# Sixteen 32x32 parts for the shifted sums of a deformable convolution, slot maps built in pairs, the middle row of offsets fourth

## The diff under test

1. `accumulate` uses sixteen 32x32 parts of the array instead of four of 64x64: 16 matmuls of 32x32 for each of the 50 products. Each covers one chunk of at most 256 columns where it was two chunks in one matmul of 512. The result lies in another order of chunks, so `pw2` is loaded in another order (16 DMAs instead of 8).
2. Only rows inside the image are multiplied and summed (`inside`): 224, 240, 256, 240 and 224 of 256 pixels for by = 0, 1, 2, 3 and 4. The padded `vpad` becomes `values_x` without padding. Slot 0 is summed over all 256 columns, so DVE zeroes two rows of the first two ring buffers beforehand (`ring_zero`).
3. `build_slots` builds a pair of slots in one call: first the upper half of one and the lower half of the other (`add_halves`, stage 0), then it waits for these (`slot_half`), then the remaining halves. Both slots are announced together. Two groups are built before the first product is summed, and group k+2 is built after the four sums of group k. The wait for `folded` is for all slots of the pair at once.
4. The order of the rows is (0, 4, 1, 2, 3) instead of (0, 4, 1, 3, 2). POOL makes the three folds of the middle row in one run of nine instructions, and then the two of by = 3. The fold buffers move, and the check `over` on ACT comes after the last x hats.
5. `warm_up(6, 0)` ahead of the first sum is gone, and so is POOL's memset of the padding.

```diff
-        RING, SLOTS, ROW, LEAD = len(ring), 25, 5, 2
+        RING, SLOTS, ROW = len(ring), 25, 5
+        GROUPS = [(s, s + 1) for s in range(0, 24, 2)] + [(24,)]
-        ROWS = (0, 4, 1, 3, 2)
+        ROWS = (0, 4, 1, 2, 3)
-        folds = [cut(10752 + c * 2304, 2304) for c in range(4)] + [turns[:, 0:2304]]
+        folds = [cut(10752 + c * 2304, 2304) for c in range(3)] + [turns[:, 0:2304], cut(17664, 2304)]
         def folded_of(row, dx):
-            return (None, 3 + dx, 6 + dx, 10 + 2 * dx, 17 + 3 * dx)[row] + 1
+            return (None, 4 + dx, 7 + dx, 12 + 3 * dx, 20 + 2 * dx)[row]
+        def inside(by):
+            y0 = max(0, 2 - by) * HW
+            return y0, PX - abs(by - 2) * HW, (by - 2) * HW
...
# SP
-            for half in range(2):
-                for c4 in range(2):
-                    for sh in range(2):
...
+            for j in range(4):
+                for i in range(4):
+                    p, row = 32 * j + 8 * i, 8 * i + chunk_of(i, j)
+                    sp.dma_start(raw2[p:p + 8, :], dram(pw2, row * 128, [(2 * 128, 2), (0, 4), (1, 128)])
+                                 ).then_inc(sem("raw2_in"), 16)
...
# POOL
-            pool.wait_ge(sem("over"), 1)
             pool.wait_ge(sem("hats_x"), 3)
             pool.wait_ge(sem("masked"), 7)
             fold_rows(3)
             pool.wait_ge(sem("hats_y"), 9)
+            mask_hats(1, 1)
+            pool.wait_ge(sem("masked"), 8)
+            pool.wait_ge(sem("over"), 1)
+            fold_rows(4, 5, 6)
             mask_hats(2, 1)
-            pool.wait_ge(sem("masked"), 8)
-            fold_rows(4, 5)
-            mask_hats(1, 1)
             pool.wait_ge(sem("masked"), 9)
-            fold_rows(6, 7, 8)
+            fold_rows(7, 8)
...
# DVE
+            for hh in range(2):
+                dve.memset(view(ring[hh], 0, [(PX, 4), (1, 2 * HW)]), 0.0).then_inc(sem("ring_zero"), 1)
...
-                    dve.tensor_tensor(out=view(ring[m % RING], 0, [(512, 2), (PX, 2), (1, PX)]),
-                                      in0=view(vpad, 2 * hh * 320 + by * HW, [(4 * 320, 2), (320, 2), (1, PX)]),
-                                      in1=view(slot(p), 0, [(0, 2), (0, 2), (1, PX)]), op=ALU.mult).then_inc(sem("window_prod"), 1)
+                    dve.tensor_tensor(out=view(ring[m % RING], y0, [(512, 2), (PX, 2), (1, n)]),
+                                      in0=view(values_x, 2 * hh * PX + y0 + dy, [(4 * PX, 2), (PX, 2), (1, n)]),
+                                      in1=view(slot(p), y0, [(0, 2), (0, 2), (1, n)]), op=ALU.mult).then_inc(sem("window_prod"), 1)
...
# PE, accumulate
-                for i in range(2):
-                    for j in range(2):
-                        ins = pe.matmul(view(bank(2 * i + hh), 0, [(1, 512)], 64 * j, 64),
-                                        view(w, 64 * i, [(1, 64)], 64 * i, 64),
-                                        view(ring[(2 * p + hh) % RING], 512 * (i ^ j), [(1, 512)], 64 * i, 64),
-                                        start=(p == 0), stop=(p == SLOTS - 1))
+                y0, n, _ = inside(ROWS[p // ROW]) if p else (0, PX, 0)
+                for j in range(4):
+                    for i in range(4):
+                        ins = pe.matmul(view(bank(i), hh * PX + y0, [(1, n)], 32 * j, 32),
+                                        view(w, 32 * i, [(1, 32)], 32 * i, 32),
+                                        view(ring[(2 * p + hh) % RING], PX * (i ^ j) + y0, [(1, n)], 32 * i, 32),
+                                        start=(p == 0 and hh == 0), stop=(p == SLOTS - 1 and hh == 1))
...
+            def add_halves(group, stage):
+                for n in range(TAPS):
+                    for s, i in zip(group, (stage, 1 - stage)):
+                        for sw in (i == 1, i == 0):
+                            if n < len(terms(s, sw)):
+                                ins = add_term(s, i, sw, n, stage == 0)
+                return ins
+            def build_slots(k):
+                group = GROUPS[k]
+                for s in group:
+                    row, dx = divmod(s, ROW)
+                    if s == 0:
+                        pe.wait_ge(sem("fold_first"), 1)
+                    elif row and dx < 3:
+                        pe.wait_ge(sem("folded"), folded_of(row, dx))
+                add_halves(group, 0).then_inc(sem("slot_half"), 1)
+                pe.wait_ge(sem("slot_half"), k + 1)
+                add_halves(group, 1).then_inc(sem("slot_ready"), len(group))
...
-            for t in range(-1, LEAD):
-                build_slots(t)
+            build_slots(0)
+            build_slots(1)
             pe.wait_ge(sem("maps_turned"), 16)
-            warm_up(6, 0)
-            for p in range(SLOTS):
-                accumulate(p, 0)
...
-                if p + LEAD < SLOTS:
-                    build_slots(p + LEAD)
-                accumulate(p, 1)
+            pe.wait_ge(sem("ring_zero"), 2)
+            for k, group in enumerate(GROUPS):
+                for p in group:
+                    accumulate(p, 0)
+                    accumulate(p, 1)
...
+                if k + 2 < len(GROUPS):
+                    build_slots(k + 2)
```

More of the change, by code:

```diff
@@ L142, in bass_preact_convs @@
         omX = cut(0, 32 * PX)
-        vpad = cut(8192, 2560)
+        values_x = cut(8192, FULL)
         hx = cut(20992, 3 * TAPS * PX)
@@ L207, in slot, with chunk_of @@
             return view(ps, (4 + s % 4) * 512, [(1, PX)], p0, n)
+        def chunk_of(i, j):
+            return 4 * ((i ^ j) // 2) + (i ^ j) % 2
         def terms(s, swapped):
@@ L372, in slow_vector @@
             dve.wait_ge(sem("slow_copied"), HW)
-            for half in (0, 64):
-                dve.tensor_scalar(ps[half:half + 64, half * 16:half * 16 + 1024], acc[half:half + 64, 0:1024], 1.0, None,
-                                  ALU.mult)
-                ins = dve.tensor_scalar(ps[half:half + 64, 1024 - half * 16:2048 - half * 16],
-                                        acc[64 - half:128 - half, 1024:2048], 1.0, None, ALU.mult)
+            for i in range(4):
+                for j in range(4):
+                    ins = dve.tensor_scalar(view(ps, i * 512, [(PX, 2), (1, PX)], 32 * j, 32),
+                                            view(acc, chunk_of(i, j) * PX, [(2 * PX, 2), (1, PX)], 32 * i, 32), 1.0, None,
+                                            ALU.mult)
             ins.then_inc(sem("window_sum"), 1)
@@ L554, in _ @@
             last.then_inc(sem("k1_maps"), 1)
-            pool.wait_ge(sem("raw2_in"), 128)
+            pool.wait_ge(sem("raw2_in"), 256)
             pool.tensor_tensor(out=view(k2, 0, [(4, 128), (1, 4)]), in0=view(raw2, 0, [(1, 128), (0, 4)]),
@@ L582, in _ @@
             pool.tensor_copy(ident16, ident).then_inc(sem("graph_ready"), 1)
-            pool.wait_ge(sem("x1_ready"), 8)
-            pool.memset(view(vpad, 0, [(320, 8), (288, 2), (1, 2 * HW)]), 0.0).then_inc(sem("vpad_zero"), 1)
             pool.wait_ge(sem("xhat1"), 4)
@@ L812, in _ @@
             row_y(1, below, above)
-            act.activation(beyond[:, 0:W], sizes_y, ACT.Relu, bias=minus_one[:, :],
-                           accum_out=over[:, 0:1]).then_inc(sem("over"), 1)
             act.wait_ge(sem("maps_turned"), 16)
@@ L817, in _ @@
             rest_of_x(1)
+            act.activation(beyond[:, 0:W], sizes_y, ACT.Relu, bias=minus_one[:, :],
+                           accum_out=over[:, 0:1]).then_inc(sem("over"), 1)
             act.wait_ge(sem("hats_x"), 3)
@@ L1095, in turn_values @@
                 dve.wait_ge(sem("value_bias"), 2 + 2 * (nq // 2))
-                dve.transpose(cols(vpad, 2 * HW, 20 * HW, nq), to_rows_in(omN[1], nq)).then_inc(sem("v0_ready"), 1)
-            dve.wait_ge(sem("vpad_zero"), 1)
+                dve.transpose(cols(values_x, 0, PX, nq), to_rows_in(omN[1], nq)).then_inc(sem("v0_ready"), 1)
             turn_values(0)
@@ L1494, in add_term @@
                                  view(folds[f % len(folds)], col * PX, [(1, PX)], 64 * i, 64),
-                                 start=(n == 0 and (i == 0 or other == 0)),
-                                 stop=(n == mine - 1 and (i == 1 or other == 0)))
-            def build_slots(t):
-                if t + 1 == 0:
-                    pe.wait_ge(sem("fold_first"), 1)
-                elif t + 1 < SLOTS and t + 1 >= ROW and (t + 1) % ROW < 3:
-                    row, dx = divmod(t + 1, ROW)
-                    pe.wait_ge(sem("folded"), folded_of(row, dx))
-                upper = [terms(t + 1, sw) if t + 1 < SLOTS else [] for sw in (False, True)]
-                lower = [terms(t, sw) if t >= 0 else [] for sw in (False, True)]
-                last = {}
-                if t >= 0:
-                    pe.wait_ge(sem("slot_half"), t + 1)
-                for n in range(max(len(l) for l in upper + lower)):
-                    for s, i, l, sw in ((t + 1, 0, upper, False), (t + 1, 0, upper, True), (t, 1, lower, True),
```

(11 more changed lines are left out.)

14 lines of the change are left out of this document (8 added, 6 removed).

## The program it belongs to

```python
om_in = depthwise3x3(x, dw_w) + dw_b
om = om_in @ om_w.T + om_b               # per pixel and group g of 8: 27 maps
off, mask = om[..., :2*K], om[..., 2*K:] # K = 9 taps: dy, dx offsets; one mask
py = y + base_y[k] + off[..., 0]         # base -1, 0, 1
px = x + base_x[k] + off[..., 1]
# bilinear sample of value = x @ vp_w.T + vp_b at (py, px); outside the image it is 0
out = einsum('nhwgk,nhwgkc->nhwgc', mask, sampled) @ op_w.T
```

## The kernel as it stood

| | |
|---|---|
| median of 3 runs | 317.4 us |
| profiled execution, its own time | 314.93 us |
| its span, first to last instruction | 313.2 us |
| PE busy | 283.4 us, 90% |
| DVE busy | 268.6 us, 86% |
| ACT busy | 159.1 us, 51% |
| POOL busy | 124.0 us, 40% |

### Profiler output for the unedited kernel

One profiled execution on the slowest core, in us unless ns is written; L12 is line 12 of the kernel. 1 busy time (PEld: TensorE's weight loads), 2 busy tenths in 40 slices (PEclk: granted clock), 3 DMA queues, 4 the chain that ended last, 5 costly groups with the idle time before them and its releaser, 6 DMA issues.

```text
span 313.2 us, 6081 instructions
## 1 busy us (share of the span) xinstructions
PE 283.4 (90%) x2294; PEld 174.7 (56%) x2294; DVE 268.6 (86%) x383; ACT 159.1 (51%) x294; POOL 124.0 (40%) x170
## 2 busy tenths in 40 slices
PE   7898999489699999999999999479999999998995
PEld 7447989227554445567785644363433334357662
DVE  8878998997975699999988666984999999999763
ACT  1395322014341999930000003697889888899221
POOL 8302999973800689799996007000000000000000
PEclk9999999889999999999999999979999999999999
DMA  3512110000000000000000000353000000000003
GB/s 103 152 40 62 33 39 0 2 0 0 3 0 0 0 1 2 2 0 2 3 2 0 2 1 0 134 137 137 1 0 0 0 0 0 0 0 2 2 2 134
DMA packets 6639, 7.83 MB, mean 25 GB/s; under 512 B 2261, under 2 KB 4821, under 8 KB 6613
## 3 DMA queue, kind: packets, MB, share of 16 engines
q1 hardware_dynamic: 6148, 6.86, 7.1%
q10 hardware_dynamic: 464, 0.62, 0.6%
HBM read 4.33 MB, written 2.10 MB: 21 GB/s over the span
## 4 chain that ended last, share of the span: by engine, by line
PE 69%; issue 10%; DVE 10%; ACT 8%; ACTq 1%; DMA 1%; DVEq 0%
PE ps L1342 16%; PE ps L1479 15%; PE ps L1597 10%; PE ps L1356 9%; PE ps L1493 6%; PE ps L1377 4%; ACT arena L885 3%; PE ps L1680 3%; ACT arena L868 2%; PE ps L1577 2%; DMA xs<-in_x 1%; ACT arena L677 1%; PE ps L1657 1%; PE ps L1368 1%; PE ps L1423 1%
## 5 line engine op out<-in xcount | busy, mean ns | idle before, releaser
L1597 PE MATMUL ps<-arena 128*128 (+1 forms) x256 | 63.2, 380 | 6.4 <-ACT arena L868 5.0
L868 ACT ACTIVATE arena<-ps 128x2048 f32<-128x2048 f32 x32 | 60.1, 1879 | 8.3 <-PE ps L1597 8.3
L1597 PEld LDWEIGHTS ps<-arena 128*128 (+1 forms) x256 | 24.3, 97 | 40.6 <-issue 14.1
L611 POOL TENSOR_TENSOR arena<-arena 128x768 f32<-128x768 f32 x21 | 40.1, 1938 | 4.8 <-ACT arena L771 4.6
L1240 DVE TENSOR_TENSOR arena<-arena 128x1024 f32 (+3 forms) x34 | 36.6, 1155 | 4.0 <-ACT arena L868 4.0
L1141 DVE TENSOR_TENSOR turns<-arena,ps 128x1024 f32<-128x1024 f32 x30 | 35.2, 1215 | 1.5 <-PE ps L1493 1.5
L1342 PE MATMUL ps<-turns,k 128*128 128x512 f32 x80 | 34.8, 594 | 0.1
L1356 PE MATMUL ps<-arena 64*64 64x240 f32 (+3 forms) x576 | 30.2, 363 | 4.4 <-issue 2.6
L1479 PE MATMUL ps<-turns,shift 64*64 64x512 f32 x200 | 33.5, 592 | 0.0
L1257 DVE TENSOR_TENSOR arena<-arena 128x1024 f32<-128x1024 f32 (+13 forms) x30 | 32.2, 1158 | 0.3
L1356 PEld LDWEIGHTS ps<-arena 64*64 64x64 f32 x576 | 27.8, 178 | 7.8 <-issue 5.1
(11 more groups left out here) (238 smaller groups left out, 516.7 us busy)
## 6 DMA issues: line engine op xcount, KB each, us to landing
scratch_x<-xs SPq DMA_DIRECT2D x4, 256.0 KB
arena<-arena SPq DMA_DIRECT2D x2, 512.0 KB, 3.2
out<-arena SPq DMA_DIRECT2D x4, 256.0 KB, 2.1
xs<-in_x SPq DMA_DIRECT2D x8, 64.0 KB
xs<-in_x ACTq DMA_DIRECT2D x8, 64.0 KB
arena<-in_toep SPq DMA_DIRECT2D x8, 56.0 KB, 2.1
arena<-in_toep SPq DMA_DIRECT2D x1, 320.0 KB, 5.2
raw<-in_pw SPq DMA_DIRECT2D x8, 40.0 KB
```

The costliest lines, as they stand in the source:

```text
L611: pool.tensor_tensor(out=view(folds[i % len(folds)], dx * 3 * PX, [(PX, 3), (1, PX)]), in0=view(hy, (by - dy) * W + (dy * 3 + dx) * PX, [( ...
L868: act.activation(E[k], ps[:, (k % 2) * 2048:(k % 2 + 1) * 2048], ACT.Exp, scale=0.5 / SPLIT ** 2, accum_out=rowsum[:, bass.ds(i, 1)]).then ...
L1597: ins = pe.matmul(bank(b0 + q), w, m[:, bass.ds(i * P + 512 * q, 512)], start=(t == 0), stop=(t == 1 and q > 0))
```

## Timing with the edit

Change in run time: -1.1%.

Four runs of the changed kernel have a median of 312.48 us (312.38 to 314.0), four of the kernel before 317.19 (316.36 to 317.96): ratio 0.9894 [0.9856, 0.9933], 4.7 us. The profiled executions say less: 314.93 us before, 312.52 after. From DVE's first product to its first transpose the stage took 186.38 - 120.80 = 65.58 us and takes 184.03 - 120.56 = 63.47 now; behind it the spans agree (310.8 - 184.03 and 313.2 - 186.38 are both 126.8), and the changed kernel enters it 0.24 us earlier. In the changed kernel sums are L1490, builds L1504, products L1151, the residual matmuls L1563.

A forecast was written before the change was run, and what follows sets the result against it. PE was taken to bound the stage (62 of 67 us in sums and builds), with DVE close behind and POOL's folds setting the end. First transpose 181.3 instead of 186.38: 317.4 - 5.1 = 312.3 us; own range 310.5 to 314.5, 8 in 10: 309.8 to 321.

The forecast's parts named there:

- Part 1: Sums on PE: sixteen parts need two rounds a product, on the mean 0.41 us where it was 0.89.
- I take the array's pace: Step in the sums: sixteen parts run at 0.87 ns a column, instructions arriving fast enough, as a short burst of loads suggested.
- Rival A: Sums: PE cannot start matmuls fast enough for sixteen parts; at 25 ns a pair about 324 us, slower; chance 0.24.
- Rival B: Sums: parts run eight at a time or pairs at 20 ns, 0.65 to 0.8 us a product; 317 us; chance 0.09.
- Part 2: DVE's products, only rows inside the image: 1.06 us for 960 elements, 0.99 for 896; all fifty 52.5 instead of 56.4 us.
- Part 3: Slot builds in pairs on PE: 24.6 us, plus 7.7 for 13 waits (0.3 each) and 25 changes of form (0.15 each).
- Part 4: Row order: POOL's nine folds end at 154.5, PE waits for them; first transpose at 181.3 instead of 186.38, gain 5.1 us.
- Rival C: PE's clock falls to half during its wait of over 4 us before slots 16 and 17; 314.0 us; chance 0.15.
- The total: Whole kernel: median 317.4 less 5.1 gives 312.3 us; chance of the forecast 0.47.

The follow-up runs named there:

- micro: Changed kernel plus eleven strings of matmuls ahead of the first sum; a round of sixteen 32x32 parts took 0.417, 0.614, 1.041 us with 128, 256, 512 columns.
- full_rows: Changed kernel with all 256 pixels multiplied and summed in every slot; stage 64.15 us against 63.47, run 314.93 us, ratio to before 0.9938.
- order_back: Changed kernel with only the row order and POOL's folds put back to the order of before; stage 61.96 us, run 311.76 us, ratio to before 0.9862.
- the three series: Timings of the unedited changed kernel: the first at 312.48 us, then two repeats at 314.9 and 313.19 us; ratios to before 0.9894, 0.9935, 0.9899.
- micro2: Changed kernel plus twelve other strings of matmuls ahead of the first sum; rounds took 0.432 us with eight parts, 0.46 with twelve, 0.828 with 384 columns.
- merged_order: Changed kernel with both products of a slot summed by one matmul set, six ring buffers, order of before; stage 60.26 us, run 310.18 us, ratio 0.9795.
- dve_mask: Against the kernel with merged sums and the order of before: last mask moved from GpSimd to DVE; stage 60.46 us, run 310.49 us, ratio to before 0.9802.

## Looking back

### Why the prediction was right or wrong

- **Part 1, the sums: here the step "I take the array's pace" failed.** A product was priced at 0.41 us, on the strength of a burst of six loads; kept up, a round of sixteen with 256 columns takes 0.614 us, and a product in the kernel 0.65 to 0.67 (a row of L1490 by four, its change of form included). A burst shows how fast parts start when all are free, not how fast they are refilled. Nor did that row carry as much as the prediction took from it: six loads in 0.20 us are 33 ns each, by which sixteen need 0.53 us and do not fit a round of 0.22. The measured 0.65 a product lies far inside the bounds I had put, 0.2 and 1.6 us.
- What it cost: of the 22 sums after 159.4, three groups of four stood on the path, each 0.7 to 0.8 us longer than the 1.9 of the forecast; with builds slightly shorter than forecast, slot 22 begins at 175.78, not 173.6. DVE's last six products took 0.3 us more than forecast (all six have 960 elements, some were taken as 896), and the way from the last of them to the transposes 0.3 us more. First transpose at 184.03, not 181.3: the whole error of 2.7 us. It came 2.4 us earlier than before the change, not 5.1.
- **Rival A** looked in the right place, the supply of parts, and a product of 0.65 us is near its own break of 20 ns a pair, 0.64 us. But its mechanism, a fixed time for each pair, falls with micro: at 128 columns the same 32 pairs take 0.417 us, 13 ns each. Its price of 4.9 us for 22 sums was too high, since the other ten hid behind DVE. **Rival B** named the size, 0.65 to 0.8 us, and "no change" as its price, 317 us; the stage still gained 2.1 us.
- The Trainium skill's rule that starts come no closer than some 25 ns (TensorE: Matmul & The Clock Gate, Part 1) does not hold between free parts here: see the first row under the last heading. Its sixteen tiles that gain 10.6 times (Part 3) are nearer: a matmul of 512 columns on the whole array comes every 0.858 us (L1599 in micro), so sixteen one after another would take 16 x 0.858 us, where sixteen parts took 1.041, 13.2 times less.
- **Part 2** was right in size: products of 896 elements come every 1.00 us (0.99 forecast); full_rows bounds the whole of it, on DVE and PE together, at 0.7 us of stage, so it was never where the gain lay.
- **Part 3**: a change of form is 0.10 us by both strings, 0.15 forecast. The build of slots 16 and 17 took 4.83 us (4.85 forecast) and those of three terms 2.98 to 3.02 (3.1).
- **Part 4** was right to 0.1 us on the folds and the build behind them. It had no waits of DVE before slot 16, where two came (1.09 us), and its own terms add up to 153.5 for the end of slot 15, not 153.7 (measured 154.8). And it did not ask what the old order would have given with the new sums: 1.5 us more (order_back), about the 1.65 us that PE stands idle for the folds in the new one.
- **Rival C** did not happen: the granted clock was 1.00 from 154.40 to 159.40. But its condition did not arise either, since PE was idle for 1.65 us there and not for 4.
- **The total.** 312.3 us was forecast and 312.48 measured, and the agreement is luck: 5.1 us of gain was forecast for the stage, which gained 2.1 (2.4 with the earlier start), while the three series gave 4.7, 1.4 and 3.7 us. At like granted clock the runs give 2.1 to 2.3 us. Taken from the 317.4 us that the forecast started from, that is some 315.1 us, outside the forecast's own 310.5 to 314.5 though inside its range of 8 in 10; the rest of the 4.7 us fits the draw of half-clock stretches in the eight runs of the first series, of which the four before have no clock on record.

### What to carry to other kernels

Price a packed array by a round that is kept up, not by a burst: single-precision matmuls on sixteen 32x32 parts cost the columns at array pace and 0.19 us a round on top, so use few, long ones (512 columns: 22% on top; 240: nearly 50%). When an engine gets faster, try the order of the work anew with it, since an order that was free with sums in four parts costs 1.5 us with sixteen. Where half-clock stretches shift a run by 1.5 us, judge a change of 2 us by the stage in the trace, and compare runs of like granted clock.

### What the runs showed of the hardware that I had not expected

- Matmuls on other parts start while the first one's second pass is still to come: the records of a burst of sixteen start some 7 ns apart, then the second passes follow. Micro's PE in two windows (us, busy and records, clock), the start of the first string and the string with 64 columns:

```profile
123.90:124.01 0.11, 0.11 (x17) 1.00 0.00 0
144.50:151.50 7.00, 3.37 (x232) 0.52 0.01 2
```

- PE can run dry. In the strings of short matmuls it stood idle for 1.32 to 2.30 us, released by "issue" (the profile shows nothing that it waited for), each time after 107 to 235 records (the rows of L1570 in micro and of L1566 in micro2); in the string with 64 columns the granted clock was 0.52 over the second window, nearly all of it at 1.2 GHz, with PE busy for 3.37 of 7 us. With 256 columns the first such gap showed as 0.22 us. The chain of the changed kernel has 0.78 us of "issue" at the branch behind the last sum, and the residual matmuls (L1563) start only after the transposes have begun; merged_order has them at 181.52, ahead of the transposes at 182.18, and no such gap. That both have one cause was not isolated.
- In dve_mask a multiplication of 768 elements a partition took DVE 2.26 us with all operands in `arena` while GpSimd folded there. An addition of the same shape there takes 0.95 us while GpSimd does nothing (L1267 of the changed kernel, at 261.6 and 266.8 us), and 1024 elements with one operand in PSUM take 1.22 us beside the folds.
